# First attention's maximum splits and normalisations on GpSimd, and the last feed-forward first layer on 512 columns

### Which function is being tuned?

```python
B, T, C, H = 8, 256, 128, 16
h = layernorm(x) * (1 + ca) + sa
q1, k1, q2, k2, v = (h @ w for w in (wq1, wk1, wq2, wk2, wv))       # 16 heads of 8
wei = softmax(q1 @ k1.T / sqrt(8)) - lamb * softmax(q2 @ k2.T / sqrt(8))
x = x + ga * (1 - lamb) * (layernorm(wei @ v) * ln_gamma + ln_beta)
h = layernorm(x) * (1 + cb) + sb
x = x + gb * layernorm(h + routed_experts(h)) ...                    # 16 experts of width 32
h = layernorm(x) * (1 + ca1) + sa1
x = x + ga1 * attention1(h)                                         # 16 heads, latent keys and values
h = layernorm(x) * (1 + cb1) + sb1
shared = gelu(h @ sw1 + sb1_) @ sw2 + sb2                           # width 256
expert_out[e] = gelu(h @ rw1[e] + rb1[e]) @ rw2[e] + rb2[e]         # 8 experts of width 256
x = x + gb1 * (shared + sum_e weight[e] * expert_out[e])            # top 2 of 8 weights
```

### Which lines change?

In the first attention the split of the maxima (`split_max`) and two normalisations (the next batch's input norm but for the first batch, and the norm in front of the first feed-forward) move from VectorE to GpSimd. The norm of the attention's output and the step into the residual, which were on GpSimd at the end of a batch's round, are made one round later. The maxima are turned one tick later (ticks 2, 6, 10, 14), and the products of v, x, k and h2 move to other ticks. In the last feed-forward one first-layer group is three matmuls over 512 columns (two batches), followed by one Gelu of 128x512; the first layer of the first four batches stands ahead of the second layer, the loops there are unrolled, and the copy of the routing weights per batch (`w9c`) is gone. The gate tables are held in two tiles, and some tiles share space.

```diff
+            def split_max(b, g):
+
+                gp.wait_ge(s_a_max, 32 * b + 8 * g + 8)
+                ge(gp, s_mtr, 4 * b + g - 3)
+                src = negmax[:, g, :, :, :].rearrange("p w t j -> p j (w t)")
+                gp.tensor_copy(mhl[:, g, :, 0, :], src).then_inc(s_mhi, 1)
+                gp.wait_ge(s_mhi, 4 * b + g + 1)
+                gp.tensor_tensor(mhl[:, g, :, 1, :], src, mhl[:, g, :, 0, :].bitcast(F32),
+                                 ALU.subtract).then_inc(s_mlo, 1)
+
+            def into_x(c):
+
+                gp.wait_ge(s_ln[1][4], c + 1)
+                gp.wait_ge(s_tabs[c % 2], 32 * (c // 2 + 1))
+                gp.tensor_tensor(og[:, :, :], on[:, :, :], tabs[:, ds(c), 0, :].broadcast_to([128, NT, C]),
+                                 ALU.mult).then_inc(s_og, 1)
+                gp.wait_ge(s_og, c + 1)
+                gp.tensor_tensor(ob[:, :, :], og[:, :, :], tabs[:, ds(c), 1, :].broadcast_to([128, NT, C]),
+                                 ALU.add).then_inc(s_ob, 1)
+                gp.wait_ge(s_ob, c + 1)
+                gp.tensor_tensor(x_all[:, ds(NT * c, NT), :], x_all[:, ds(NT * c, NT), :], ob[:, :, :],
+                                 ALU.add).then_inc(s_xc, 1)
...
             def body(b):
+                if has(b, -1):
+                    split_max(b - 1, 3)
+                if has(b, -2):
+                    inverse_std(1, b - 2)
+                    normalise(1, b - 2, on, o_t)
                 if has(b, 1):
                     inverse_std(0, b + 1)
+                    if b >= 0:
+                        gp.wait_ge(s_xt, b + 1)
+                        normalise(0, b + 1, xn1, x_all[:, NT * (b + 1):NT * (b + 2), :])
                 if has(b, 0):
                     spread_v(b, 0)
+                    split_max(b, 0)
+                if has(b, -2):
+                    into_x(b - 2)
+                if has(b, 0):
+                    split_max(b, 1)
+                if has(b, 1):
+                    split(b + 1, 0)
+                    split(b + 1, 1)
                 if has(b, -2):
                     inverse_std(2, b - 2)
-                if has(b, 1):
-                    split(b + 1, 0)
+                    ge(gp, s_h2p, b - 2)
+                    normalise(2, b - 2, xn2, x_all[:, NT * (b - 2):NT * (b - 1), :])
                 if has(b, 0):
+                    split_max(b, 2)
                     spread_v(b, 1)
-                if has(b, 1):
-                    split(b + 1, 1)
                 if has(b, -1):
                     c = b - 1
                     gp.wait_ge(s_rc, 2 * c + 2)
@@ -554,18 +592,6 @@
                     ge(gp, s_ln[1][4], c)
                     gp.tensor_tensor(o_t[:, :, :].rearrange("p t (g x) -> p g t x", g=G), prod[:, :, 0, :, :],
                                      prod[:, :, 1, :, :], ALU.subtract).then_inc(s_o, 1)
-                    inverse_std(1, c)
-                    normalise(1, c, on, o_t)
-                    gp.wait_ge(s_ln[1][4], c + 1)
-                    gp.wait_ge(s_tabs[c % 2], 16 * (c // 2 + 1))
-                    gp.tensor_tensor(og[:, :, :], on[:, :, :], tabs[:, ds(c), 0, :].broadcast_to([128, NT, C]),
-                                     ALU.mult).then_inc(s_og, 1)
-                    gp.wait_ge(s_og, c + 1)
-                    gp.tensor_tensor(ob[:, :, :], og[:, :, :], tabs[:, ds(c), 1, :].broadcast_to([128, NT, C]),
-                                     ALU.add).then_inc(s_ob, 1)
-                    gp.wait_ge(s_ob, c + 1)
-                    gp.tensor_tensor(x_all[:, ds(NT * c, NT), :], x_all[:, ds(NT * c, NT), :], ob[:, :, :],
-                                     ALU.add).then_inc(s_xc, 1)
...
-            def gelus(c, i, f2):
-
-                n = 9 * c + f2
+            def gelu1(q, f):
+
+                n = NF1 * q + f
                 act.wait_ge(f_h, n + 1)
-                for k in range(2):
-                    f = 2 * f2 + k
-                    ins = nc.scalar.activation(hid[:, i, f, :], ps_b[(i + f2) % 2][:, k * T:(k + 1) * T], ACT.Gelu,
-                                               bias=wl("b1b", f, 1))
-                ins.then_inc(f_ge, 1)
-
-            def high1(c, i):
-
-                nc.scalar.activation(h4s[:, i, 0, :], h2t[:, ds(T * c, T)], ACT.Copy).then_inc(f_xh, 1)
+                if f == 0 and q >= 2:
+                    act.wait_ge(f_se, 2 * NT * (q - 1))
+                nc.scalar.activation(hid[:, q % 2, f, :], ps_b[n % 2][:, :], ACT.Gelu,
+                                     bias=wl("b1b", f, 1)).then_inc(f_ge, 1)
+
+            def high1(q):
+
+                nc.scalar.activation(h4s[:, q % 2, 0, :], h2t[:, 2 * T * q:2 * T * (q + 1)],
+                                     ACT.Copy).then_inc(f_xh, 1)
 
             def before_last1():
                 act.wait_ge(c_ev, 16 * B)
-                high1(0, 0)
-                high1(1, 1)
-                for f2 in range(NF1 // 2):
-                    gelus(0, 0, f2)
+                high1(0)
+                high1(1)
+                for f in range(NF1):
+                    gelu1(0, f)
...
+                if h % 8 == 0:
+                    ge(dve, s_mlo, 4 * (b - 1) + g + 1)
                 nc.vector.tensor_reduce(negmax[:, g, w, :, j],
                                         ps_s[n % 3][:, :].rearrange("p (t k) -> p t k", t=NT), AX.X, ALU.max,
                                         negate=True).then_inc(s_a_max, 1)
-
-            def split_max(b, g):
-                dve.wait_ge(s_a_max, 32 * b + 8 * g + 8)
-                ge(dve, s_mtr, 4 * b + g - 3)
-                src = negmax[:, g, :, :, :].rearrange("p w t j -> p j (w t)")
-                nc.vector.tensor_copy(mhl[:, g, :, 0, :], src).then_inc(s_mhi, 1)
-                dve.wait_ge(s_mhi, 4 * b + g + 1)
-                nc.vector.tensor_tensor(mhl[:, g, :, 1, :], src, mhl[:, g, :, 0, :].bitcast(F32),
-                                        ALU.subtract).then_inc(s_mlo, 1)
...
-                        split_max(b, p // 4)
                     if p == 1 and has(b, 1):
                         if b == 0:
                             dve.wait_ge(s_xin, 16)
                         ge(dve, s_ln[0][4], b + 1)
                         ln_stats(0, b + 1, lambda t: x_all[:, ds(NT * (b + 1) + t), :].rearrange("p a c -> p (a c)"))
-                    if p == 5 and has(b, 1):
+                    if b == -1 and p == 1:
                         dve.wait_ge(s_ln[0][3], b + 2)
-                        ge(dve, s_xt, b + 1)
                         for t in range(NT):
                             ins = nc.vector.tensor_scalar(xn1[:, t, :].unsqueeze(1), x_all[:, ds(NT * (b + 1) + t), :],
                                                           meanvar[0][:, t, 0:1], rstd[0][:, t:t + 1], ALU.subtract,
                                                           ALU.mult)
                         ins.then_inc(s_ln[0][4], 1)
-                    if p == 5 and has(b, -2):
+                    if p == 7 and has(b, -2):
                         c = b - 2
                         dve.wait_ge(s_xc, c + 1)
                         ge(dve, s_ln[2][4], c)
                         ln_stats(2, c, lambda t: x_all[:, ds(NT * c + t), :].rearrange("p a c -> p (a c)"))
-                    if p == 9 and has(b, -2):
-                        c = b - 2
-                        dve.wait_ge(s_ln[2][3], c + 1)
-                        ge(dve, s_h2p, c)
-                        for t in range(NT):
-                            ins = nc.vector.tensor_scalar(xn2[:, t, :].unsqueeze(1), x_all[:, ds(NT * c + t), :],
-                                                          meanvar[2][:, t, 0:1], rstd[2][:, t:t + 1], ALU.subtract,
-                                                          ALU.mult)
-                        ins.then_inc(s_ln[2][4], 1)
...
-                    if p == 1 and has(b, -1):
+                    if p == 2 and has(b, -1):
                         turn_max(b - 1, 3, b)
-                    if p in (5, 9, 13) and has(b, 0):
+                    if p in (6, 10, 14) and has(b, 0):
                         turn_max(b, p // 4 - 1, b)
-                    if p == 2 and has(b, 0):
+                    if p == 3 and has(b, 0):
                         wait_emptied(pe, 0, "v", b)
                         for t in range(NT):
                             ins = mm(ps_x[:, t * C:(t + 1) * C], ht[:, t * 128:(t + 1) * 128], we("wv0"),
                                      start=True, stop=True)
                         ins.then_inc(s_v, 1)
-                    if p == 6 and has(b, 1):
+                    if p == 5 and has(b, 1):
                         wait_emptied(pe, 0, "xT", b)
                         pe.wait_ge(s_ln[0][4], b + 2)
                         turn(ps_x, xn1, s_xt)
@@ -1385,10 +1375,10 @@
                         pe.wait_ge(s_ht, b + 2)
                         wait_emptied(pe, 0, "q", b)
                         project(0, s_q)
```

(130 more changed lines are left out.)

### Where does the old version spend its time?

How to read it: one execution, slowest core, us unless ns; L and a number is a source line. 1 busy time by engine, 2 the same in 40 slices (tenths; PEclk the granted TensorE clock), 3 DMA queues, 4 the chain that set the end, 5 groups by cost and what they waited for, 6 DMA issues and landing times.

```text
span 736.5 us, 15787 instructions
## 1 busy us (share of the span) xinstructions
PE 634.1 (86%) x5307; PEld 423.1 (57%) x5307; DVE 521.4 (71%) x1257; ACT 477.5 (65%) x1056; POOL 312.3 (42%) x483
## 2 busy tenths in 40 slices
PE   4789889889888989676789999989998789999995
PEld 2444444444443444565556565566565679999895
DVE  3788999999999137654797888888888135444445
ACT  2168888888888755001779889889899662444431
POOL 4142454553551340165767777878777100000000
PEclk9579999999999989897699999999999889999999
DMA  8321431431331000001021021021020000000000
GB/s 320 92 64 54 115 92 31 111 93 42 100 92 43 7 2 0 1 1 48 14 53 45 16 59 44 19 55 48 19 51 2 1 1 8 8 8 7 7 9 15
DMA packets 19149, 33.07 MB, mean 45 GB/s; under 512 B 4650, under 2 KB 11219, under 8 KB 18948
## 3 DMA queue, kind: packets, MB, share of 16 engines
q1 hardware_dynamic: 19044, 32.12, 15.9%
q0 software_dynamic: 32, 0.02, 0.0%
HBM read 8.95 MB, written 1.07 MB: 14 GB/s over the span
## 4 chain that ended last, share of the span: by engine, by line
PE 47%; DVE 22%; ACT 13%; issue 11%; POOL 5%; DMA 0%; ACTq 0%; DVEq 0%; POOLq 0%; SPq 0%
PE bank L1645 9%; DVE negmax L953 8%; PE bank L1592 6%; PE bank L1314 5%; PE bank L1520 4%; ACT prob L796 4%; PE bank L1335 4%; PE bank L1361 3%; PE bank L1531 3%; PE bank L1510 2%; ACT hid L853 2%; DVE negmax L1144 2%; DVE clip L1137 2%; PE bank L1431 2%; ACT probt L805 2%
## 5 line engine op out<-in xcount | busy, mean ns | idle before, releaser
L953 DVE TENSOR_REDUCE negmax<-bank 128x2 f32<-128x512 f32 x256 | 164.0, 684 | 13.4 <-PE bank L1314 12.9
L673 ACT ACTIVATE probs<-bank 128x512 f32<-128x512 f32 x256 | 139.1, 596 | 34.9 <-PE bank L1321 32.6
L621 POOL TENSOR_TENSOR dec<-clip,w_late 128x512 f32<-128x512 f32 x128 | 139.3, 1094 | 48.9 <-DVE clip L1137 40.4
L796 ACT ACTIVATE prob<-dec,negmax 128x256 f32<-128x256 f32 x256 | 116.6, 511 | 16.5 <-DVE negmax L1144 15.4
L1137 DVE TENSOR_SCALAR clip<-bank 128x512 f32<-128x512 f32 x128 | 87.1, 681 | 30.8 <-PE bank L1510 28.9
L853 ACT ACTIVATE hid<-bank,w_late 128x256 f32<-128x256 f32 x144 | 57.9, 472 | 72.1 <-PE bank L1592 71.9
L1520 PE MATMUL bank<-w_early,prob 128*128 128x128 f32 x512 | 86.9, 294 | 14.7 <-ACT prob L796 14.2
L1314 PEld LDWEIGHTS bank<-stack 32*128 32x128 f32 x512 | 41.8, 194 | 78.7 <-DVE negmax L953 58.7
L1314 PE MATMUL bank<-stack 32*128 32x256 f32 x512 | 68.1, 341 | 21.5 <-DVE negmax L953 20.6
L1144 DVE TENSOR_REDUCE negmax<-dec 128x2 f32<-128x512 f32 x128 | 86.3, 675 | 0.0
L1335 PE MATMUL bank<-probs,v 128*32 128x256 f32 x1024 | 81.8, 391 | 3.5 <-ACT ot L679 3.5
(11 more groups left out here) (226 smaller groups left out, 935.7 us busy)
## 6 DMA issues: line engine op xcount, KB each, us to landing
stack<-hl SPq DMA_DIRECT2D x96, 128.0 KB
stack<-hl SPq DMA_DIRECT2D x128, 64.0 KB, 2.1
w_late<-in_late SPq DMA_DIRECT2D x1, 3379.0 KB, 14.6
tabs<-table_rows SPq DMA_DIRECT2D x8, 384.0 KB, 3.8
out<-x_all SPq DMA_DIRECT2D x8, 128.0 KB, 1.9
w_early<-in_early SPq DMA_DIRECT2D x1, 960.0 KB, 5.3
x_all<-in_x SPq DMA_DIRECT2D x1, 896.0 KB, 6.7
stack<-zeros SPq DMA_DIRECT2D x32, 16.0 KB
```

The costliest lines, as they stand in the source:

```text
L621: gp.tensor_tensor(dec[:, u % 4, :], clip[:, u % 2, :], wl("decay"), ALU.mult).then_inc(c_mul, 1)
L673: nc.scalar.activation(probs[:, r % 2, j, :], ps_t[n % 3][:, :], ACT.Exp, scale=SCALE0).then_inc(s_exp, 1)
L796: ins = nc.scalar.activation(prob1[:, h % 2, t * T:(t + 1) * T], dec[:, h % 4, t * T:(t + 1) * T], ACT.Exp, bias=negmax1[:, h % 4, t:t + 1])
L953: nc.vector.tensor_reduce(negmax[:, g, w, :, j], ps_s[n % 3][:, :].rearrange("p (t k) -> p t k", t=NT), AX.X, ALU.max, negate=True).then_i ...
```

### How fast was the old version?

| what | value |
|---|---|
| median of three runs | 737.92 us |
| the profiled execution's own time | 738.45 us |
| its span | 736.5 us |
| TensorE busy | 634.1 us (86%) |
| VectorE busy | 521.4 us (71%) |
| ScalarE busy | 477.5 us (65%) |
| GpSimd busy | 312.3 us (42%) |
| one 128x512 row maximum on VectorE (L953) | 684 ns |
| one 128x128 normalisation on GpSimd (L506) | 795 ns |
| second layer of one token tile in the chain that ended last (L1645, 36 matmuls, at 635.89 us) | 4.02 us |
| first layer pieces of that chain, 6 matmuls (at 700 us) | 0.98 to 1.00 us |
| first Gelu of the last feed-forward issued, and end of the span | 596.86 and 736.5 us |

### What did the forecast say?

VectorE was taken to bound the first attention, with TensorE and ScalarE some 10% behind, and TensorE the last feed-forward. The sum was 737.9 - 11 - 16 + 1 = 712 us, range 701 to 725 us.

### Did it help?

Change in run time: -0.94%.

The changed kernel takes 731.29 us (median of five, 730.64 to 733.49), against 737.92 us before (736.78 to 742.12). The ratio is 0.9906, with a 95% interval from 0.988 to 0.9932. The profiled execution took 730.64 us, with a span of 728.8 us against 736.5.

The account below looks back on a forecast made before the run.

Parts of the forecast that it names:

- The matmul of 512 columns: Last feed-forward, first layer: one takes 0.22 us against 0.294 us for two of 256 columns; 216 matmuls give 16 us.
- the case in which the wide matmul costs as much as two narrow ones: Last feed-forward: 512 columns cost as much as two times 256, that gain falls away, 728 us; no chance of its own.
- ScalarE was taken to follow: Last feed-forward: 18 Gelus of 128x512 take 12.3 us, about as long as TensorE's 18 x 0.66 us; no gain counted.
- VectorE's relief: First attention: splits and two normalisations leave VectorE, 21.5 us busy time; half counted, 11 us, TensorE and ScalarE bound next.
- Late maxima, the rival that was priced at 1 us for each of 32 groups: First attention: GpSimd hands split maxima over late, TensorE waits; with useless wide matmuls 759 us; slower overall had chance 0.04.
- The price in the tail: End of the first attention: one longer normalisation gives 1 us back.

### Why was the prediction wrong in size, though right in direction?

The prediction said 712 us, from 11 us in the first attention, 16 us in the last feed-forward and 1 us back at the end of the first attention. The kernel took 731.29 us, outside the range of 701 to 725. In the traces the first attention gave 5.9 us, the last feed-forward 3.8 us, the end of the first attention took 1.6 us back and the experts with the second attention 0.4 us.

**The main cause of the measured gain, and of its smallness.** In the last feed-forward the gain of 3.8 us comes from one Gelu of 512 columns in place of two of 256, and the wide matmul, from which 16 us were forecast, does nothing: with 256-column matmuls and the rest as changed the kernel took 731.64 us, with two Gelus and the wide matmul 735.79 us. The stage from the second attention's last gate to the end was 156.7 us before, 152.9 us after and 157.2 us with two Gelus. In the first attention 2.64 us less work of VectorE per batch made the batch 0.1 to 1.2 us shorter. Part of the reason is that TensorE was close behind (with the late load moved and 1.06 us of its matmuls left out besides, a batch became 0.62 us shorter), and part that one group's maxima came late (with their load moved, the spread was gone).

**The matmul of 512 columns was mis-sized; this is the step that failed most.** The prediction read 0.147 us between matmuls of 256 columns, and a duration of 296 ns for one, and concluded that the weight load is part of the spacing. From this it took 0.22 us for 512 columns, 0.074 us less than for two of 256, and 216 x 0.074 = 16 us. Measured were 1.67 us for six, 0.278 us each, against 1.71 us for twelve of 256, 0.285 us for two. The spacing goes by columns, and the loads fit beside it. The duration of one says nothing on this: one of 256 columns has a median of 283 ns and one of 512 a median of 397 ns, while in an unbroken run they follow each other 143 and 278 ns apart, so they overlap in different measure. The stretches with twelve in a row were in the chain of the kernel before, and 1.71 / 12 was there to be read, but one size alone did not show whether loads or columns set it. The prediction named the case in which the wide matmul costs as much as two narrow ones, and gave it 728 us, but as an exception outside its range. That case came true; that 728 us is only 3 us off is in part luck, since the first attention gave 5 us less than was counted there and the Gelu gave 3.8 us that were not.

The Trainium skill, page "TensorE: Matmul & The Clock Gate", section "Back-to-back issue gap", gives 518 cycles (216 ns) for an isolated matmul of 512 columns and about 131 ns in a sustained stream, and says that the spacing in a stream is set by load and matmul together. Here fp32r matmuls of 512 columns come 278 ns apart at the upper clock, and the loads do not count; the measurement decides.

**ScalarE was taken to follow, and it was the one that gave.** The prediction put ScalarE's turn at nothing. The first layer runs in a ring of two banks. While a group is computed (0.98 us), the other bank is emptied (0.85 us with two Gelus, 0.70 us with one), and two groups come round in 1.89 or 1.75 us. The prediction had both durations (473 ns for 256 columns, 686 ns for 512), but used them only to see that ScalarE would not be slower than TensorE. The Trainium skill, page "ScalarE: Activation LUTs", section "What ACT_TABLE_LOAD costs", gives 280 ns + 0.833 ns per element for an activation with a pointer as bias, 93 ns of it overlapped between neighbours. An estimate from that page's figures is 0.89 us for two of 256 columns and 0.71 us for one of 512, one fixed part less per pair. The traces agree nearly: 0.85 us for two, 0.70 us for one.

**VectorE's relief was counted at one half, 11 us; the first attention gave 5.9 us, 4.7 of them in its loop.** That VectorE set the pace was right, but not alone, and one half was a guess close to what a regular batch gives, 1.16 of 2.65 us; few batches were regular, and the last two were shortened by 1.2 and 0.3 us only. Before, VectorE waited for scores 1.14 us per batch, in and right behind the ticks with projections. A reading that fits, and that no run takes apart tick by tick: each tick ends with the slower of the engines, and with three score banks little is carried to the next one, so work taken from VectorE in a tick where TensorE is nearly as late is worth little. Three measurements bear on it. With the max rows loaded earlier each of the first five batches takes 25.99 us against 27.15 before, for VectorE's 22.89 us of work against 25.54. With the splits put back on VectorE, 1.24 us of work, a regular batch is 26.41 us, 0.42 us more. And with 1.06 us of projection matmuls left out the batch became 0.74 us shorter in the kernel before and 0.62 us in the changed one with its maxima loaded earlier, where a chain of splits and normalisations on GpSimd then stands in the path.

**Late maxima, the rival that was priced at 1 us for each of 32 groups, came true for one group per batch, and in some batches only.** It was not GpSimd's splits that made them late: with the splits back on VectorE two of five batches were late as well. The maxima of the last group are turned one tick later than before, and their load then met the DMA queue busy with a stack: ready at 161.45 us, issued at 162.25, and TensorE started at 165.69, 0.69 us after the last maximum. With that load moved ahead of the stack's the kernel took 729.04 us, 2.3 us less by medians whose intervals overlap, the loop was 0.7 to 2.1 us shorter than in the three traces with the old place, and its first five batches became equal. Whether the later tick or the second table load in the same queue (0.92 us of issue for two where there was 0.43 us for one) made it late was not separated.

**The price in the tail was about right.** The end of the first attention and its router took 55.7 us instead of 54.1, with 1 us expected. The cause of the 1.6 us was not separated: the mean granted clock of this stretch is 0.87 before and 0.85 after, which makes about 14 and 17 us at the lower level (1.2 GHz), so part of it can be the clock and not the longer normalisation.

### What carries over to other kernels?

Before halving the number of matmuls, look in the chain for a run of them without a wait in between and divide: if the spacing can be explained by columns alone, only a second width in the same kernel tells whether loads count. In a ring of two buffers, add one producer's and one consumer's time: a shorter consumer pays even where it is not the busiest engine. Where engines hand over every tick, sum the slower engine tick by tick before counting relief, and when a hand-over moves by a tick, look at the DMA queue at its new place.

### What was not expected of the hardware?

Matmuls of fp32r took 0.278 us for 512 columns at the upper clock level, in line with 0.1425 us for 256, while weight loads stood beside them without effect (57.8 us of loads with narrow matmuls, 39.2 us with wide ones, and 153.1 and 152.9 us for the last feed-forward).

The stretch at the lower clock level at the start of the first attention differs between executions. The granted clock was 0.50 from 25 us until 45 us in the kernel before and until 55 us in the run with the max rows loaded first, and in the run with two Gelus it was 1.00 from the start to the first reciprocal. That reciprocal came at 74.1, 75.8 and 77.7 us in three traces of one and the same first attention. The lower clock alone does not explain the shift: 75.8 us belongs to the run that never had it there, and 74.1 us to the changed kernel, which had about 24 us of it between 20 us and this mark. Such a shift is as large as some of the effects here, so the loop was compared by the distance of its marks.
